# Extra TensorE matmuls beside the input projection, before the z projection and at four slots of each chunk

**Trace summary.** The page is one execution under the profiler, slowest core; times in us unless marked ns, Lnnn a source line. Parts: engine busy times, 40 slices in busy tenths (PEclk is TensorE's granted clock), DMA queues, the critical chain, the costliest instruction groups (busy, mean ns, idle before and its releaser), DMA issues. The chain is left out here.

```text
span 2616.9 us, 29758 instructions
## 1 busy us (share of the span) xinstructions
PE 2166.5 (83%) x8960; PEld 1380.5 (53%) x8960; DVE 2266.4 (87%) x3240; ACT 1631.1 (62%) x2418; POOL 1864.6 (71%) x1534
## 2 busy tenths in 40 slices
PE   5668969788897978979888897988889798897967
PEld 2345645555555555645555464554555555555544
DVE  3899898999999898898989989898998989898950
ACT  4556757566675766757576675757667575664621
POOL 3575877858688695877868687785868779596833
PEclk8758989899798999989899898989989898896979
DMA  4011211111111121111111121111111111111201
GB/s 124 33 33 40 65 50 53 61 33 53 53 56 54 46 61 45 50 53 54 61 41 54 41 66 49 54 62 33 53 53 60 54 46 60 35 53 45 61 17 41
DMA packets 92944, 134.24 MB, mean 51 GB/s; under 512 B 12000, under 2 KB 42976, under 8 KB 92784
## 3 DMA queue, kind: packets, MB, share of 16 engines
q1 hardware_dynamic: 92784, 132.34, 16.6%
HBM read 123.13 MB, written 9.18 MB: 51 GB/s over the span
## 5 line engine op out<-in xcount | busy, mean ns | idle before, releaser
L729 DVE TENSOR_TENSOR_SCAN h<-d_a,carry,d_bu 128x512 f32<-128x512 f32 x1024 | 1301.4, 1274 | 52.3 <-ACT d_a L571 51.0
L967 POOL TENSOR_TENSOR d_bu<-delta_u,b_rows 128x1024 f32<-128x1024 f32 x512 | 1202.3, 2357 | 4.7 <-DMA b_rows<-b_rows_hbm 0.6
L571 ACT ACTIVATE d_a<-delta,a_neg 128x512 f32<-128x512 f32 x1024 | 698.6, 689 | 773.4 <-DVE h L729 770.2
L429 PE MATMUL ht<-ident,h 128*128 128x128 f32 x4096 | 696.8, 304 | 299.2 <-DVE y_t L739 281.9
L429 PEld LDWEIGHTS ht<-ident,h 128*128 128x128 f32 x4096 | 538.2, 156 | 682.3 <-issue 323.9
L739 DVE SCALAR_TENSOR_TENSOR y_t<-ht,c_t,y_t 128x512 f32<-128x512 f32 x960 | 700.9, 732 | 99.5 <-PE ht L429 97.5
L1004 POOL TENSOR_TENSOR carry<-h,one 128x4 f32<-128x4 f32 x256 | 51.2, 200 | 538.4 <-DVE h L729 538.4
L508 PE MATMUL dn<-w_down_sb,hidden 128*128 128x256 f32 x1280 | 326.2, 400 | 33.0 <-POOL hidden L1023 30.2
L488 PE MATMUL ring<-x_t,w_up_sb 128*128 128x512 f32 x640 | 304.0, 599 | 6.9 <-ACT silu_gate L647 5.1
L481 PE MATMUL ring<-x_t,w_gate_sb 128*128 128x512 f32 x640 | 305.4, 601 | 0.0
L508 PEld LDWEIGHTS dn<-w_down_sb,hidden 128*128 128x128 f32 x1280 | 242.0, 199 | 80.8 <-POOL hidden L1023 51.8
(11 more groups left out here) (104 smaller groups left out, 1901.5 us busy)
## 6 DMA issues: line engine op xcount, KB each, us to landing
b_rows<-b_rows_hbm SPq DMA_DIRECT2D x256, 256.0 KB, 3.4
coef_rows<-coef_rows_hbm SPq DMA_DIRECT2D x128, 256.0 KB, 3.4
xa<-L_attn_x_in SPq DMA_DIRECT2D x16, 512.0 KB, 3.8
xr<-L_attn_x_in SPq DMA_DIRECT2D x16, 512.0 KB, 3.8
out<-xr SPq DMA_DIRECT2D x16, 512.0 KB, 2.9
w_in_sb<-L_attn_W_in_in SPq DMA_DIRECT2D x1, 1024.0 KB, 6.4
w_gate_sb<-L_ffn_experts_gate_in SPq DMA_DIRECT2D x2, 512.0 KB, 5.0
w_up_sb<-L_ffn_experts_up_in SPq DMA_DIRECT2D x2, 512.0 KB, 5.7
```

Of the source, the lines that this page charges most:

```text
L429: last = nc.tensor.transpose(HT[q % HTS][:, j * P:(j + 1) * P], H[:, (NS * c + n) % HS, j, a * P:(a + 1) * P], IDN[:, :])
L571: nc.scalar.activation(DA[i % DAS][:, :], DL[:, r, j, :], ACT.Exp, scale=ANEG[:, j, n:n + 1]).then_inc(ex.sem, 1)
L729: nc.vector.tensor_tensor_scan(H[:, (NS * s + n) % HS, j, :], DA[(n * J + j) % DAS][:, :], BU[:, (2 * n + j // 2) % 4, j % 2, :], CARRY[:, ...
L967: nc.gpsimd.tensor_tensor(BU[:, (2 * n + h) % 4, :, :], DU[:, 2 * h:2 * h + 2, :], BB[:, n % 2, :].unsqueeze(1).to_broadcast([P, 2, T]), A ...
```

**Old kernel.**

| what | value |
|---|---|
| time, median of 3 (lowest, highest) | 2618.73 us (2616.53, 2619.06) |
| the profiled execution: own time / span | 2618.73 us / 2616.9 us |
| TensorE matmul busy | 2166.5 us, 83%, 8960 instructions |
| VectorE busy | 2266.4 us, 87% |
| GpSimd busy | 1864.6 us, 71% |
| ScalarE busy | 1631.1 us, 62% |
| mean granted TensorE clock | 0.890 |

**Reference program.**

```python
x = x + _layernorm(mamba(_layernorm(x), ...))
x = x + _layernorm(ffn(_layernorm(x), ...))

# mamba: D_INNER 512, D_STATE 16, D_CONV 4, DT_RANK 16
xz = einsum('bld,de->ble', x, W_in); x_in, z = split(xz, 2)
u = silu(causal depthwise conv(x_in, 4 taps) + conv_b)
dt_lr, Bm, Cm = split(einsum('bld,de->ble', u, W_xproj))
delta = softplus(dt_lr @ W_dt + b_dt); A = -exp(A_log)
h_t = exp(delta_t * A) * h_{t-1} + (delta_t * u_t) * Bm_t      # 16 states per channel
y_t = einsum('bdn,bn->bd', h_t, C_t)
out = ((y + D_skip * u) * silu(z)) @ W_out

# ffn: 8 experts of width 128, top 2 of a softmax router, and a shared expert of width 256
out = sum_e coef[t, e] * ((silu(x @ gate_e) * (x @ up_e)) @ down_e) + shared(x)
```

**Modification.** One function is added: `keep_warm(bank)` is one matmul of the identity with 512 columns of the input weights into a PSUM bank that is overwritten later; its result is never read. It is called sixteen times in a step: once ahead of each of the four `x_in` and of the four `z` projections, into the bank that the projection then fills; twice at the end of slot 2, into the ring bank of the first `y_t` transposes; twice at the end of slot 6, into `dn0`; and twice at the end of each of slots 15 and 16, into `dn1`. The calls of slots 2, 6 and 15 have waits of their own ahead of them: for the reader before of the bank.

```diff
                         ffn_part(s, lo, t)
                     if prep:
                         prep_part(s, lo, 1 - r, t)
+                    if ffn and t == 2:
+                        pe.wait_ge(*ring_user_before(s, lo, "yd", 0))
+                        keep_warm(ring_bank("yd", 0))
+                        keep_warm(ring_bank("yd", 0))
+                    if ffn and t == OUT_PE - 1:
+                        pe.wait_ge(resid["y"].sem, resid["y"].at(s - 2, 2))
+                        keep_warm(DN[0])
+                        keep_warm(DN[0])
+                    if ffn and t in (15, 16):
+                        if t == 15:
+                            pe.wait_ge(resid["o"].sem, resid["o"].at(s - 1))
+                        keep_warm(DN[1])
+                        keep_warm(DN[1])
...
+            def keep_warm(bank):
+
+                nc.tensor.matmul(bank[:, :], IDN[:, :], WIN[:, 0, 0:T], start=True, stop=True)
+
             def x_in(s, lo, j):
 
                 if j == 0:
                     pe.wait_ge(xt.sem, xt.at(s + 1))
                 pe.wait_ge(*ring_user_before(s, lo, "xin", j))
+                keep_warm(ring_bank("xin", j))
                 for k in range(KM):
...
                     if t == Z_PE[j]:
                         pe.wait_ge(*ring_user_before(s, lo, "z", j))
+                        keep_warm(ring_bank("z", j))
                         for k in range(KM):
```

**Outcome.** The edit cost 1.2% of the run time.

The changed kernel took 2647.76 us (median of 4 runs, 2644.72 to 2653.87) against 2618.57 us for the kernel before: a ratio of 1.0116 with a 95% interval of 1.0102 to 1.0132, 29 us slower. Its profiled span is 2649.6 us. The mean granted TensorE clock rose from 0.890 to 0.94, TensorE's busy time from 2166.5 to 2276.8 us; VectorE's busy time stayed (2266.4 before, 2267.9 after), so all that was lost is VectorE standing idle. The trace is of an execution of 2651.34 us, that of the kernel before of one of 2618.73 us.

What follows compares the result with a forecast made beforehand. VectorE was taken to bound slots 0 to 18. Losses of 2.5 and 0.5 us less 1 us won made 2 us a step, some 30 us over 16 steps against 2619 us; forecast 2643 us, range 2598 to 2685.

Steps and rivals of the forecast that it cites:

- Step 1: Slots 0 to 18: VectorE bounds the kernel, busy 52.95 of 55 us, despite TensorE clocks of 0.57 and 0.74.
- Step 2: Second window, 16 us, TensorE and VectorE both full: three calls and part of slot 6's four cost VectorE 2.5 us.
- Step 3: The call ahead of the last z projection stands before the router and costs 0.5 us more a step.
- Step 4: Slot 6: the pair of projections took 4.54 us instead of 3.8; 1 us a step is won back there.
- Step 5: From 1329 us on, TensorE is busy 87.17 of 92 us at clock 0.97; the change hardly reaches it.
- The other side: Clock up through slots 2 to 18, router reached earlier: 2 us a step won, 2587 us; faster by over 0.2%: 0.27.

**Why the prediction was right, and which of its steps were not.**

The prediction was 2643 us with a range of 2598 to 2685 us; measured were 2647.76 us. Its terms add up to 2 us a step, some 30 us or 2649 us, so the stated 2643 is 6 us below its own sum without a reason. The traces show 2.29 us a step. The direction and the size held, but two terms missed in opposite directions, and that the sum came out is luck.

**The main cause.** Extra matmuls of 0.85 us each stand ahead of results for which VectorE, the bounding engine, waits, where TensorE has no gap to hide them. In a mean step VectorE lost 1.43 us ahead of the second convolution, behind the four calls of slot 6; 1.17 us ahead of the third, mostly behind the call of slot 9; and 0.58 us ahead of the router, behind the call of slot 18. Behind the calls of slots 11 and 12, up to VectorE's add of slot 14, no part grew by more than 0.02 us. By the runs, counted off one after the other: with the pair of slot 6 left out the kernel still took 1.0105 of the time before, with the four calls ahead of the input projections out as well 1.0013, and with the four ahead of the z projections out as well 0.9947. Each difference times 2616 us: the input projections' calls cost 24 us, the z projections' 17 us, the pair 3 us (no more than the uncertainty of the two ratios), and the six calls in TensorE's idle time gained 14 us. That is not additive in every order: the pair of slot 6 alone, on top of the kernel before, cost 9 us.

**Step 1, VectorE bounds slots 0 to 18, so that TensorE's half clock there costs it little.** Right. The change raised the clock in slots 0 to 5, around slot 6 and in slots 14 to 18 (in one step 0.57 to 0.78 in the 22 us up to slot 6, and 0.74 to 0.90 in the 17 us from slot 12 on), and from VectorE's normalization add of slot 3 to its first convolution 0.31 us a step were won, no more. With no extra matmuls but the six of slots 2, 15 and 16 0.47 us were won there and 0.28 us ahead of the router.

**Step 2, the 16 us from about slot 7 on are full on both sides, so VectorE pays for the calls there: 2.5 us a step.** Right in size, 1.43 + 1.17 = 2.60 us, and only partly for its reason. The rows that carried it were TensorE busy for 15.21 of 16 us at full clock with VectorE idle for 0.28. It charged above all three calls that land in this stretch, 2.7 us. Of the calls of slots 9, 11 and 12 only that of slot 9 cost anything at its place: with it and the call of slot 18 left out, the part ahead of the third convolution shrank by 0.86 us. The larger share came from the four calls of slot 6: with the pair behind its projections left out, the 1.43 us came back whole. What the prediction did not see is the link. It is not the projections that come late but the state transposes behind them, because ScalarE has to scale a transposed tile before it turns to the next convolution's first tap: in one step ScalarE stood 3.25 us for those transposes where it had stood 0.73.

**Step 3, the call ahead of the router: 0.5 us a step.** Right: 0.58 us. The part ahead of the router took 18.15 us in every step, the length of a call more than the 17.29 us of 9 of 13 steps before; the other 4 steps before had taken 18.2 us already.

**Step 4, one microsecond a step won at the first projection.** Wrong in size: it was 0.31 us. The prediction read TensorE's loss as VectorE's: the pair of projections in slot 6 took 4.54 us instead of 3.8 in the step that it looked at, but VectorE waited for the first tap for 1.20 us in that very step, and for 0.93 us where the clock was full. From the add of slot 3 to the first convolution no step of any kernel took less than 11.08 us, with extra matmuls ahead of the projections or without; the mean before was 11.56, so about 0.47 us was all there was to win. One step of the changed kernel, with 13.19 us, gave part of it back.

**Step 5, the change hardly reaches the stretch behind the router.** Wrong: from the router to the next step's slot 3 it shrank by 0.60 us a step. The clock had fallen there before as well, though rarely: it was 0.94 and 0.93 on average in two of its ten-microsecond pieces (from 60 and from 80 us behind VectorE's add of slot 14), against 0.97 and 0.99 in the changed kernel. With only the six calls of slots 2, 15 and 16 this stretch gave 0.74 of the 1.46 us won a step. Steps 4 and 5 missed by 0.69 and 0.60 us in opposite directions.

**The other side, that a clock kept up through slots 2 to 18 wins 2 us a step and gives 2587 us.** Its condition came true: in 9 of 14 steps of the changed kernel the clock never fell from about slot 3 to far behind the router. Its conclusion did not: eight of these nine steps took 156.4 to 157.1 us, above the mean of 154.87 before, and the ninth, the last and shorter in every kernel, 154.4 us against 152.1 before. What a better clock is worth here is seen in the kernel with only the six calls of slots 2, 15 and 16: 14 us in all. The ten calls that stand outside TensorE's idle time cost more.

**What stays open.** Taking out two of the costly calls (slots 9 and 18) returned 0.86 us a step at each of their places, and yet only about 3 us in all, since 1.43 us a step was lost elsewhere while the clock fell in every step again. That the clock is the reason is read from the traces and not shown by a run that restores it without the two calls. For it speaks the first tap (a wait of 2.98 us where the half clock meets the first projection, against 0.93 us). For the stretch from the router to the next slot 3 the steps of the changed kernel, the last left aside, speak for it: with 6.8 us at half clock (an estimate from the granted clock) it took 102.5 us, with 10.2 us 102.9 to 103.2, and with 13.7 us 104.2 to 105.3. Without the two calls no step stayed below 10.2 us, but steps with 10.2 us took 103.6 to 104.0, so the amount alone does not settle it, and where the clock falls counts too. The same kernel also differs between executions: with only the six calls it took 2595.87 and 2598.56 us at a mean clock of 0.922 to 0.923, and 2603.88 to 2607.42 us at 0.917 to 0.919. Why the same sequence of TensorE instructions passes at full clock in some steps and not in others is open too.

**What to carry to other kernels.**

Before adding work to keep TensorE's clock up, find the slots where TensorE itself waits for another engine, and put it there only: six such calls gained 14 us, ten others around the projections cost 44, and the traces put most of that at those few of them behind which the bounding engine waits. Extra work in an engine without gaps is paid by the engine that reads its results, here in part through a third one whose order of work ties two results together. And a change of TensorE's load is worth checking part by part over many steps, because what one place returns another can take: two calls fewer gave 1.72 us a step at their places and took 1.43 us of it back elsewhere.

**What the runs showed of the hardware.**

The granted clock had two levels in these traces, 0.50 and 1.00, with windows in between where it changed. It fell in two kinds of places. One is where TensorE does little, mostly 128-column transposes that wait for VectorE. In the kernel before it was recorded busy for 4.17 of the last 7.30 us before a fall, and for 9.75 of 13.90 us at a clock of 0.50 behind it (windows, columns as above):

```profile
1265.00:1272.30 7.30, 4.17 (x25) 3.15 (x23) 7.26 (x13) 2.77 (x4) 7.17 (x5) 1.00 0.10 36
1273.98:1287.88 13.90, 9.75 (x43) 8.24 (x42) 13.71 (x19) 6.36 (x11) 13.23 (x18) 0.50 0.23 64
```

The other is less obvious: with two calls left out, TensorE was recorded busy for 2.00 of 2.00 us in window after window and the clock still fell, from 1.00 to 0.50 at about 1224.8 us. What TensorE did just before it fell was this (timeline of that kernel; L448 the state transposes, L561 the delta projection, which uses 16 of the 128 rows):

```profile
1221.47 0.60 PE L448 MATMUL ht<-ident,h 128*128 128x128 f32 x4
1222.00 1.12 PE L561 MATMUL ring<-x_dbl,w_dt_sb 16*128 16x512 f32 x2
1223.05 0.66 PE L448 MATMUL ht<-ident,h 128*128 128x128 f32 x4
1223.63 1.12 PE L561 MATMUL ring<-x_dbl,w_dt_sb 16*128 16x512 f32 x2
1224.69 1.01 PE L448 MATMUL ht<-ident,h 128*128 128x128 f32 x4
1225.48 3.27 PE L527 MATMUL dn<-w_down_sb,hidden 128*128 128x256 f32 x8
```

The down projection of eight matmuls then took 3.27 us; in a step of the changed kernel the same sequence, with the second 16-row projection at 1229.08 us, kept the full clock and the down projection took 1.89 us:

```profile
1229.08 1.12 PE L559 MATMUL ring<-x_dbl,w_dt_sb 16*128 16x512 f32 x2
1230.13 0.66 PE L447 MATMUL ht<-ident,h 128*128 128x128 f32 x4
1230.62 1.89 PE L526 MATMUL dn<-w_down_sb,hidden 128*128 128x256 f32 x8
```

The Trainium skill, page "TensorE: Matmul & The Clock Gate", section "What's actually happening", says that the gate follows how busy TensorE has recently been. By that rule the low clock of slots 0 to 5 is as expected, and the trace agrees (4.17 of 7.30 us busy ahead of the fall). The fall at 1224.8 us is not one that the recorded busy time accounts for, with 2.00 of 2.00 us before and during it. The ends of matmuls are modelled in this profile, so short gaps between them can be hidden in that figure. A busy share read from a profile does not by itself promise the full clock.
